# A two-layer graph kernel: the contraction of the messages in two visits of half a batch, or in pieces of two groups spread over the slots

### What does this kernel compute?

```python
def layer0(x, adj, W, b):                       # per batch of 64: x, adj are [128, 128]
    A = adj + eye
    d = (sum(A, -1) + 1e-6) ** -0.5
    return relu((d[:, None] * A * d[None, :]) @ x @ W.T + b)

def layer1(x, adj, W1, b1, W2, b2, gamma, beta):
    hi, hj = x @ W1[:H], x @ W1[H:]
    h = relu(hi[:, None, :] + hj[None, :, :] + b1)      # [128, 128, 128]
    y = layernorm(h @ W2 + b2) * gamma + beta           # over the last axis
    return einsum('ij,ijh->ih', adj, y)                 # the contraction

x = layernorm(x + layer0(x, adj, ...))
x = layernorm(x + layer1(x, adj, ...))
```

### Which lines change?

The contraction is cut into 16 pieces a batch, each of the two groups of one slot (four matmuls, one for each column tile), and the pieces are put behind the products of twelve of the slots: two behind slot 15 of the same batch, the others behind slots 0 to 5 and 7 to 11 of the next. The bias product moves from slot 7 to slot 11, and the pickup on VectorE from slot 11 to slot 12. ScalarE's copy into `a` waits for the piece that read that slot of `a`, not for half a batch. The order of nodes within the groups changes with it, so that the four column tiles share the two groups of a slot. At the end of the last batch, six pieces of the first half follow the last slot.

```diff
-    PE_HALF1 = 7
-    PE_HALF0 = 14
+
+    SUM_HERE = {15: (0, 1)}
+    SUM_BACK = {0: (2,), 1: (3,), 2: (4,), 3: (5,), 4: (6,), 5: (7,), 7: (8, 9), 8: (10, 11), 9: (12,), 10: (13,), 11: (14, 15)}
+    PE_ADD_B2 = 11
...
         def node(g, e):
-            return 32 * (g % COLG) + UNITS * (g // COLG) + e
+
+            return 32 * (2 * (g % 2) + e // 2) + 2 * (g // 2) + e % 2
...
             def move_a(s, p, base):
-                if p % HALFP == 0:
-
-                    after_earlier(ac, contracted, half_no(s - 1, p // HALFP))
+
+                after_earlier(ac, contracted, base + (p + 1 - PAIRS))
                 ac.wait_ge(a_made, base + (p + 1))
...
-            def contract_half(s, half):
-                if half == 0:
+            def contract(s, p):
+                if p == 0:
 
                     after_earlier(pe, acc_sum, s - 1)
-                pe.wait_ge(w_ready, half_no(s, half))
-                pe.wait_ge(a_moved, (s - 1) * PAIRS + (half + 1) * HALFP)
-                for step in range(half * HSTEPS, (half + 1) * HSTEPS):
-                    for b in range(2):
-                        for q in range(COLG):
-
-                            g = COLG * step + q
-                            at = ZP + ZW * (2 * g + b) - (UNITS * step + 2 * b)
-                            last = pe.matmul(contr[32 * q:32 * q + 32, 0:2 * HID].rearrange("p (e w) -> p e w", e=2), z[:, at:at + ZW],
-                                             a[:, g, :].rearrange("p (b w e) -> p b e w", b=2, e=2)[:, b, :, :],
-                                             start=(step == 0 and b == 0), stop=False)
+                if p % HALFP == 0:
+                    pe.wait_ge(w_ready, half_no(s, p // HALFP))
+                    pe.wait_ge(a_moved, (s - 1) * PAIRS + (p + HALFP))
+                for q in range(COLG):
+
+                    at = ZP + ZW * (COLG * p + q) - 2 * p
+                    last = pe.matmul(contr[32 * q:32 * q + 32, 0:2 * HID].rearrange("p (e w) -> p e w", e=2), z[:, at:at + ZW],
+                                     a[:, 2 * p + q // 2, :].rearrange("p (b w e) -> p b e w", b=2, e=2)[:, q % 2, :, :],
+                                     start=(p == 0), stop=False)
                 last.then_inc(contracted, 1)
...
-                    if p == PE_HALF1 and not first:
-                        contract_half(s - 1, 1)
-                        add_b2(s - 1)
                     if p == PE_TRANSPOSE and not last:
                         transpose_x1(s + 1)
                     if p == PE_PROJECT and not last:
                         project(s + 1)
-                    if p == PE_HALF0:
-                        contract_half(s, 0)
+                    if not first:
+                        for back in SUM_BACK.get(p, ()):
+                            contract(s - 1, back)
+                        if p == PE_ADD_B2:
+                            add_b2(s - 1)
+                    for here in SUM_HERE.get(p, ()):
+                        contract(s, here)
...
             pe.wait_ge(a_moved, BATCH * PAIRS - 3)
-            warm(18, TURN[PAIRS - 4])
-            contract_half(BATCH, 1)
+            for p in range(2, HALFP):
+                contract(BATCH, p)
+            warm(16, TURN[PAIRS - 4])
+            for p in range(HALFP, PAIRS):
+                contract(BATCH, p)
             add_b2(BATCH)
```

More of the change, by code:

```diff
@@ L115, in gnn_two_layer_kernel @@
         z = sb("z", [N, ZP + ZW * (N // 2)])
-        wn = sb("wn", [N, COLG, GROUPS // COLG, UNITS])
+        wn = sb("wn", [N, COLG, PAIRS, 2])
         accsum = sb("accsum", [N, 2])
@@ L134, in gnn_two_layer_kernel @@
         a_stat = sem("a_stat")
+        contracted = sem("contracted")
         sq_ready = sem("sq_ready")
@@ L147, in gnn_two_layer_kernel @@
         wn_ready = sem("wn_ready")
-        contracted = sem("contracted")
         loaded = sem("loaded")
@@ L308, in weights @@
                 k = half_no(s, half)
[L309 to L313, removed]
+                adj_v = adjt[:, ds(at, 1), :].rearrange("p o (q r) -> p (o q) r", q=COLG)[:, :, 2 * half * HALFP:2 * (half + 1) * HALFP]
+                gp.tensor_tensor(nw[:, 3, :].rearrange("p (c q r) -> p q c r", q=COLG, r=2), adj_v.rearrange("p q (c r) -> p q c r", r=2),
+                                 y0[:, :].rearrange("p (c q r) -> p q c r", q=COLG, r=2), ALU.mult).then_inc(nw_w, 1)
                 gp.wait_ge(nw_w, k)
@@ L319, in weights_by_node @@
             def weights_by_node(s, half):
-                C = HALF // COLG
                 if half == 0:
                     after_earlier(gp, summed, s - 1)
-                gp.tensor_tensor(wn[:, :, half * C:(half + 1) * C, :], nw[:, 3, :].rearrange("p (c q e) -> p q c e", q=COLG, e=UNITS),
-                                 nw[:, 2, :].rearrange("p (c q e) -> p q c e", q=COLG, e=UNITS), ALU.mult).then_inc(wn_ready, 1)
+                gp.tensor_tensor(wn[:, :, half * HALFP:(half + 1) * HALFP, :], nw[:, 3, :].rearrange("p (c q r) -> p q c r", q=COLG, r=2),
+                                 nw[:, 2, :].rearrange("p (c q r) -> p q c r", q=COLG, r=2), ALU.mult).then_inc(wn_ready, 1)
             def add_uv(s, n, first):
@@ L340, in add_uv @@
                 gp.wait_ge(h_dve, (b - 1) * PAIRS + (GATE[n] + 1))
-                q, c = (2 * p) % COLG, 2 * p // COLG
-                u = uv[:, late, 0, :].rearrange("p (q c e) -> p q c e", q=COLG, e=UNITS)[:, q:q + 2, c, VUNITS:UNITS]
+                u = uv[:, late, 0, :].rearrange("p (g b c r) -> p g b c r", g=2, b=2, r=2)[:, :, 1, p, :]
                 gp.tensor_tensor(uplusv[:, n % SUMBUF, :, :, :], u.unsqueeze(3).broadcast_to([HID, 2, UNITS - VUNITS, N]),
@@ L510, in iteration @@
                         residual(s + 1, slot_ahead)
-                    if p == 12 and not first:
+                    if p == 13 and not first:
                         level(s - 1)
@@ L539, in iteration @@
                             take_stats(done, part)
-                        if p == 11 and part == 0 and not first:
+                        if p == 12 and part == 0 and not first:
                             pick_even(s - 1)
-                        if p == 11 and part == 2 and not first:
+                        if p == 12 and part == 2 and not first:
                             pick_odd(s - 1)
@@ L605, in _ @@
             ve.tensor_tensor(nw[:, 0, :], y0[:, :], var[:, :], ALU.mult).then_inc(nw_q, 1)
[L606 to L609, removed]
+            adj_v = adjt[:, ds(end, 1), :].rearrange("p o (q r) -> p (o q) r", q=COLG)[:, :, 2 * HALFP:4 * HALFP]
+            ve.tensor_tensor(nw[:, 3, :].rearrange("p (c q r) -> p q c r", q=COLG, r=2), adj_v.rearrange("p q (c r) -> p q c r", r=2),
+                             y0[:, :].rearrange("p (c q r) -> p q c r", q=COLG, r=2), ALU.mult).then_inc(nw_w, 1)
             ve.wait_ge(nw_q, k)
@@ L617, in _ @@
             ve.tensor_tensor(z_v, nw[:, 3, :].rearrange("p (u r) -> p u r", r=2), nw[:, 2, :].rearrange("p (u r) -> p u r", r=2), ALU.mult).then_inc(w_ready, 1)
-            ve.tensor_tensor(wn[:, :, C:2 * C, :], nw[:, 3, :].rearrange("p (c q e) -> p q c e", q=COLG, e=UNITS),
-                             nw[:, 2, :].rearrange("p (c q e) -> p q c e", q=COLG, e=UNITS), ALU.mult).then_inc(wn_ready, 1)
+            ve.tensor_tensor(wn[:, :, HALFP:2 * HALFP, :], nw[:, 3, :].rearrange("p (c q r) -> p q c r", q=COLG, r=2),
+                             nw[:, 2, :].rearrange("p (c q r) -> p q c r", q=COLG, r=2), ALU.mult).then_inc(wn_ready, 1)
             pick_even(BATCH)
@@ L804, in add_b2 @@
                 for q in range(COLG):
-                    last = pe.matmul(contr[32 * q:32 * q + 32, 0:2 * HID], wn[:, q, :, :].rearrange("p c e -> p (c e)"), b2two[:, :, :].rearrange("p e w -> p (e w)"),
+                    last = pe.matmul(contr[32 * q:32 * q + 32, 0:2 * HID], wn[:, q, :, :].rearrange("p c r -> p (c r)"), b2two[:, :, :].rearrange("p e w -> p (e w)"),
                                      start=False, stop=True)
```

### What does the profiler show before the change?

The page is one execution under the profiler, slowest core; times in us unless marked ns, Lnnn a source line. Parts: engine busy times, 40 slices in busy tenths (PEclk is TensorE's granted clock), DMA queues, the critical chain, the costliest instruction groups (busy, mean ns, idle before and its releaser), DMA issues.

```text
span 2427.1 us, 179241 instructions
## 1 busy us (share of the span) xinstructions
PE 2395.2 (99%) x76858; PEld 2200.4 (91%) x76858; DVE 2304.3 (95%) x8667; ACT 2233.0 (92%) x4996; POOL 1184.5 (49%) x2429
## 2 busy tenths in 40 slices
PE   7999999999999999999999999999999999999998
PEld 6999998989989988999899989999999999989997
DVE  7999999999999999999999999999999999999997
ACT  7999999999999999999999999999999999999996
POOL 3454544544545545545455444544544545445443
PEclk9999999999999999999999999999999999999999
DMA  1000000000000000000000000000000000000000
GB/s 26 9 13 9 13 13 8 13 10 12 13 9 13 13 8 13 12 9 13 8 13 13 8 13 9 12 13 9 13 13 9 13 8 13 13 8 13 13 5 7
DMA packets 39061, 27.36 MB, mean 11 GB/s; under 512 B 4528, under 2 KB 38448, under 8 KB 38448
## 3 DMA queue, kind: packets, MB, share of 16 engines
q1 hardware_dynamic: 37584, 17.06, 2.6%
q10 hardware_dynamic: 864, 0.33, 0.1%
HBM read 13.18 MB, written 4.19 MB: 7 GB/s over the span
## 4 chain that ended last, share of the span: by engine, by line
PE 93%; ACT 4%; issue 2%; DVE 0%; DMA 0%; ACTq 0%; POOL 0%; POOLq 0%; DVEq 0%
PE ring L779 70%; PE contr L795 19%; PE misc L764 3%; ACT a L660 2%; ACT h L651 2%; PE contr L805 1%; DMA b1c<-in_b 0%; ACT x1t L676 0%; ACT h L638 0%; ACT h L643 0%; ACTq L736 0%; DVE st L445 0%; ACT supp_t L672 0%; ACT lnv L681 0%; POOLq L50 0%
## 5 line engine op out<-in xcount | busy, mean ns | idle before, releaser
L779 PE MATMUL ring<-w2m,h 128*32 128x128 f32 x65536 | 1889.5, 273 | 8.6 <-issue 4.7
L779 PEld LDWEIGHTS ring<-w2m,h 128*32 128x32 f32 x65536 | 1824.6, 110 | 42.2 <-issue 22.0
L445 DVE BATCH_NORM_STATS2 st<-a 128x6 f32<-128x256 f32 x4096 | 1442.6, 411 | 102.7 <-ACT a L660 102.1
L660 ACT ACTIVATE a<-ring 128x1024 f32<-128x1024 f32 x1024 | 1197.4, 1170 | 166.5 <-PE ring L779 166.5
L437 DVE TENSOR_SCALAR h<-uv 128x128 f32<-128x128 f32 x3712 | 883.6, 292 | 0.0
L651 ACT ACTIVATE h<-uv 128x128 f32<-128x128 f32 x2564 | 824.6, 416 | 0.1
L343 POOL TENSOR_TENSOR uplusv<-uv 128x512 f32<-128x512 f32 x383 | 400.2, 1045 | 421.1 <-DVE h L437 421.1
L795 PE MATMUL contr<-a,z 128*32 128x256 f32 x8192 | 498.2, 389 | 1.1 <-DVE z L617 1.1
L795 PEld LDWEIGHTS contr<-a,z 128*32 128x32 f32 x8192 | 308.2, 108 | 139.6 <-POOL z L317 2.4
L301 POOL TENSOR_TENSOR nw<-y,var 128x64 f32<-128x64 f32 x127 | 46.6, 367 | 422.3 <-ACT y L686 422.3
L643 ACT ACTIVATE h<-uplusv 128x512 f32<-128x512 f32 x383 | 247.6, 646 | 0.0
(11 more groups left out here) (82 smaller groups left out, 1044.7 us busy)
## 6 DMA issues: line engine op xcount, KB each, us to landing
adjn<-in_adj SPq DMA_DIRECT2D x64, 64.0 KB, 2.0
nodes<-in_x SPq DMA_DIRECT2D x64, 64.0 KB, 2.1
adjt<-in_adj_t SPq DMA_DIRECT2D x64, 64.0 KB, 2.6
out<-adjn SPq DMA_DIRECT2D x64, 64.0 KB, 1.6
ident<-in_ident ACTq DMA_DIRECT2D x1, 64.0 KB, 2.3
w0t<-in_w_t ACTq DMA_DIRECT2D x1, 64.0 KB, 2.4
b0r<-in_b ACTq DMA_DIRECT2D x1, 64.0 KB, 3.1
w2raw<-in_w SPq DMA_DIRECT2D x1, 64.0 KB, 2.9
```

The costliest lines, as they stand in the source:

```text
L445: last = ve.bn_stats(st[:, n0:n0 + 2, :].rearrange("p e c -> p (e c)"), a[:, g, 2 * b * HID:2 * b * HID + 2 * HID])
L660: ac.activation(a[:, 2 * p:2 * p + 2, :].rearrange("p g x -> p (g x)").rearrange("p (c w e) -> p c e w", c=4, e=2), ring[:, r:r + 2, :].re ...
L779: last = pe.matmul(ring[c:c + 32, 2 * TURN[p] + half, HID * e:HID * (e + 1)], h[:, p % HRING, half * UNITS + e, c:c + 32], w2m[:, :], star ...
```

### What were the times without the change?

| | before |
|---|---|
| median of 3 runs | 2423.09 us (2421.4 to 2427.3) |
| the profiled execution, its own time | 2428.93 us |
| its span | 2427.1 us |
| TensorE matmuls busy | 2395.2 us (99%) |
| VectorE busy | 2304.3 us (95%) |
| ScalarE busy | 2233.0 us (92%) |
| GpSimd busy | 1184.5 us (49%) |
| granted TensorE clock, mean | 0.999 |
| chain that ended last, by engine | PE 93%, ACT 4%, issue 2% |

### What was expected?

TensorE was taken to bound the kernel, with 36.7 us of work a batch. Shorter waits (0.25 us a batch, 16 us) and 2 us at the end, together 18 us off 2423, gave 2405 us, range 2384 to 2434.

### Did it help?

Change in run time: -0.43%.

| | before | after |
|---|---|---|
| median, each of 8 runs | 2425.32 us | 2415.15 us |
| range of the runs | 2421.4 to 2428.35 us | 2413.0 to 2416.47 us |
| ratio, 95% interval | | 0.9957 (0.9946 to 0.9968) |
| span of the profiled execution | 2427.1 us | 2413.1 us |
| TensorE / VectorE / ScalarE busy | 2395 / 2304 / 2233 us | 2385 / 2309 / 2273 us |

The kernel became faster by 10.2 us, 0.43%. The distance is taken between the starts of slot 0 in batches 2 and 64, divided by 62. It fell by 0.21 us, which is 13.1 us in all, nearly the whole 14.0 us between the two profiled spans.

What follows compares the result with a forecast made beforehand.

Steps and rivals of the forecast that it cites:

- TensorE bounds the kernel, at 36.7 us of work a batch: Whole batch: slots, visits, small products and bias product on TensorE need 36.7 us, against 37.34 us between first-half visits.
- A switch between kinds of matmul costs nothing: Between slots and the sixteen pieces of 0.45 us on TensorE: changing the kind of matmul was expected to cost nothing.
- Spread work takes TensorE's short waits on ScalarE and VectorE away, 0.25 us a batch: Through each batch: ScalarE and VectorE run more evenly, so TensorE's short waits on them go; 0.25 us a batch, 16 us.
- The 0.6 us: TensorE's time a batch between summed work and measured distance, the most to win; 0.33 us placed in the second-half visit.
- Part of the lost time is the issue of instructions and stays: In each batch on TensorE: part of the 0.6 us is instruction issue and remains after the change; no separate size given.
- The wait of slot 15 on copy 13: Slots 12 to 14 carry no other work, so slot 15 waits for slot 13's copy; no size of its own.
- the way to the slower side: Slot 15 waits or switches cost: twenty at 0.02 us, 26 us, giving 2447 us; slower by over 0.3% had chance 0.20.
- A quarter of that price: A quarter of the 26 us for added switches of kind was said to leave the time where it is.
- Two microseconds at the end: Last batch: first-half visit moved behind slot 15 lets the closing chain start up to 3.6 us earlier; 2 us taken.

### Why was the prediction right, and where it was off?

The prediction was 2405 us, within 2384 to 2434, faster by over 0.3% with a chance of 0.60. The time is 2415.15 us, 0.43% faster than before.

**The main cause of the outcome.** TensorE has 36.7 us of work in a batch of 37.4 us, and before it lost 0.71 us a batch. Two losses went with the pieces spread over both halves. The 0.28 us ahead of the two projections, a wait for ScalarE's copy of `x1t`, went because ScalarE is 0.8 us or less behind through slots 7 to 12. And the pauses inside slots, where TensorE waits for no semaphore and goes on 1.27 to 1.64 us after a packet of instructions has ended, fell from 0.28 to 0.05 us. One loss came: slot 15, now straight behind 12, 13 and 14, waits 0.33 us more for the copy of slot 13. The sum, 0.28 and 0.23 less 0.33 us, is 0.18 of the measured 0.21 us a batch; the rest is small losses around slot 7, among them waits on the copy of slot 4 and on GpSimd's `z`.

Two runs show the first and the third: with nothing but the projections put one slot later, the kernel before took 0.9955 of its time; and with one piece moved behind slot 14 and two put behind slot 0, the changed kernel took 0.9864 of the time before. With the new node order and the old places the time was 0.9996, so the places alone are the cause. The second is shown in place and size, but what ends it is read from the timing of the instruction packets; no run changed the supply of instructions alone. The pauses took 0.27 us a batch with the new node order and the old places, 0.30 with the second half alone spread, 0.17 with the first half alone and 0.05 with both. Before, they grew from slot 3 to slot 7, at the end of a row of nine slots without a visit, and slots 8 to 11, right behind the visit, had none. A visit has as many instructions in 3.62 us as a slot in 1.75, so it would fit that a long row of slots uses them up faster than they come. That is argued, not tested.

**TensorE bounds the kernel, at 36.7 us of work a batch.** Right. The version with one piece behind slot 14 and two behind slot 0 ran at 36.92 us a batch.

**A switch between kinds of matmul costs nothing.** Right. A piece takes 0.45 us between slots, the eighth part of a visit of 3.62 us, and slots with pieces show a median loss of 0.01 us or less.

**Spread work takes TensorE's short waits on ScalarE and VectorE away, 0.25 us a batch.** The size was near, 0.21 us, but it was taken for a part of one number and is the difference of two, and over a third of what went was no wait on either engine. So the nearness is partly luck. The 0.6 us came from one batch (the mean is 0.71), and 0.33 us of it was placed in the second-half visit, from a chain row of 3.95 us against 3.62. In that batch the visit did pause, but after its first two matmuls, where it waits for no semaphore. TensorE's weight loads in order of time, kernel before:

```profile
1228.79 0.14 PEld L795 LDWEIGHTS contr<-a,z 128*32 128x32 f32 x4
1229.26 0.83 PEld L795 LDWEIGHTS contr<-a,z 128*32 128x32 f32 x20 [0.33 <-issue]
```

It went on 1.45 us after the end of a packet of instructions, and in the other 61 batches from 2 to 63 no pause inside the second-half visit cost the matmuls more than 0.19 us (0.24 us here). The largest loss, 0.28 us in the mean, was at the projections. That batch had it too, some 0.26 us, and the prediction did not place it. The Trainium skill, Perfetto Trace Analysis, section Optimization Strategy, says to find the gaps on the limiting engine and what blocks it there, and that interleaving stretches with different limits can help. The trace agrees with the first; of the second, the runs show a limit: the first half alone interleaved made the kernel 2.7% slower.

**Part of the lost time is the issue of instructions and stays.** It was there and did not stay: the pauses inside slots fell from 0.28 to 0.05 us a batch. The forecast left this gain out, as it left out the loss ahead of slot 15.

**The wait of slot 15 on copy 13.** The prediction named it as the way to the slower side and left it out of the sum; the number that it gave there, 2447 us, priced the switches alone. A quarter of that price is 6.4 us, which with the 2 us of the end makes the kernel some 4 us slower and does not leave the time where it is. This is the step that failed in size: it came in every batch, and took back 0.33 of the 0.57 us that went. Most of it could be read from the kernel before, where slot 15 stood 2.42 us behind that copy with a visit of 3.62 us ahead of it. Without the visit it would stand 1.20 us ahead of the copy. As the pieces behind slots 8 to 11 come later than the old visit, ScalarE is 1.14 us less behind at slot 13 (0.81 against 1.95), which leaves 0.06 us ahead, and the start needs 0.14 us behind: a wait of 0.20 us, against 0.33 us more measured. With the first half spread alone, the same sum forecast a wait of 1.34 us, and 1.32 were measured.

**Two microseconds at the end.** Wrong. Slot 15 of the last batch no longer has a visit of 3.62 us ahead of it, but six pieces of the batch before now stand behind slots 0 to 5 of the last one, 2.7 us, so it comes only 1.1 us sooner after slot 0. And the stretch from the end of slot 15 to the end of the kernel grew from 15.5 to 17.6 us. From slot 0 of the last batch to the end the kernel takes 1.1 us more, not 2 less. The chain at the end, kernel before:

```profile
2411.86 1.11 ACT a L660
...
2416.79 0.24 DVE z L617
2417.07 3.87 PE contr L795 x55
```

and kernel after:

```profile
2395.76 3.68 PE contr L790 x62
2399.44 3.77 PE ring L767 x32
2403.21 3.76 PE contr L790 x64
```

Before, TensorE waited there for VectorE's weights `z`, and its warm-up matmuls ran in the shadow of that. After, `z` is written at 2401.39 us, but eight pieces and then 16 warm-up matmuls (L767, 3.77 us) stand in TensorE's own row until 2403.21 us. The filler seems to be on the path now, 1.8 us of it; no run left it out.

Of the 14.0 us between the two profiled executions, 13.1 us came in the batches (16 forecast), 1.1 us was lost in the last batch and the end (2 us gain forecast), and 2.0 us came ahead of slot 0 of batch 2. Of the last, 1.1 us is chance: an input (`b1c`) took 4.55 us to land in the profiled execution before and 3.41 us in the one after, and slot 0 of the first batch started at 18.5 us in the kernel before and at 17.1 to 17.5 us in all the others. The medians are only 10.2 us apart, as the profiled execution before, at 2428.93 us, was 3.6 us above its median. So its 0.71 us lost a batch may be some 0.04 us more than in a usual execution (an estimate, from 3.6 less 1.1 us over 64 batches).

### What carries over to other kernels?

A block of other work on the limiting engine is also a pause in which the engine behind it catches up with emptying the banks. Before spreading such a block, take from the trace, for every stage that follows, the distance from the copy that it needs to its start, and subtract what leaves: whatever falls under the least distance (0.14 us here) becomes a wait. Then place the pieces by the lag of the engine behind, not evenly, and look at "99% busy" with distrust, as start-to-start distances against the undisturbed rate found 0.7 us a batch under it. A pause inside a block that waits for nothing isn't the fault of another engine; compare its end with the packets that bring instructions. Spreading one block and leaving the other can cost more than both in place.

### What did the runs show of the hardware?

- From the end of ScalarE's copy to the first matmul that needed it passed 0.14 us, in the waiting slots of the kernels here (15 in the changed one, 1 with a piece behind slot 14, 15 with the first half spread). From the end of its copy of `x1t` to the projections it was 0.05 us, in all 60 batches before and with the first half spread; the slots wait for three semaphores and the projections for one, and whether that is the difference wasn't tested. The Trainium skill, Perfetto Trace Analysis, section Summary: the profiler window per engine type, says that the time in which a ScalarE instruction's semaphore reaches its reader lies outside its reported window; the 0.14 us would agree.
- A wait of 0.3 us of TensorE before a slot shows as 0.07 to 0.19 us of "issue" and a slot of 1.95 us, since a matmul of 128 columns is drawn with 273 ns at a rate of 0.218 us for four; the waits view laid 4.5 us of it to VectorE, whose tiles had been ready for 6 us.
- Over batches 3 to 62 of all the kernels here, 259 of 269 pauses over 0.13 us between two matmuls of one slot ended 1.25 to 1.65 us after the end of a packet of instructions; the packets are of 16 KB and take 1.1 us in the median, one about every 4 us. The longest pause was 0.9 us.
- Four contraction matmuls of 256 columns take 0.453 us, the bias product's four, of the same size, 0.43. The contraction reads its moving operand with a stride of two elements, the bias product without; whether that is the cause wasn't tested.
- The granted clock was 0.999 to 1.000, the level of 2.4 GHz, in every kernel, also where TensorE waited 1.3 us in each batch.
